# Another choice of the 24 weight pieces that stay on chip between averaging and rounding

### Which function is being tuned?

```python
q, k = l2norm(x @ Wq), l2norm(x @ Wk); v = x @ Wv; a = sigmoid(x @ Wg)     # 8 heads of 128
S = a[..., None] * S + k[..., None] * v[:, :, None, :]; o = einsum('bhkv,bhk->bhv', S, q)
x = layernorm(x + o @ Wo)

def weight_quant(w):
    scale = 1.0 / jnp.clip(jnp.mean(jnp.abs(w)), 1e-05)
    return jnp.clip(jnp.round(w * scale), -1.0, 1.0) / scale
def bitlinear(x, w, b):
    return jnp.einsum('bsd,fd->bsf', act_quant(rmsnorm(x)), weight_quant(w)) + b
h = gelu(bitlinear(x, w1, b1))              # w1 4096 x 1024
x = layernorm(x + bitlinear(h, w2, b2))     # w2 1024 x 4096
```

### What was edited?

The 24 held pieces are chosen in another way. Of the first matrix it is now every fourth piece (0, 4, ..., 28) in blocks 0 to 7, and 1, 2, 5, 6, 9, 10, 13, 14 in blocks 8 to 15, instead of pieces 0 to 15. Of the second matrix it is 32, 36, ..., 60 instead of 32 to 39. The order of averaging follows (held first, then those not held, with the last four held ones of the first matrix after them, and the held ones of the second at the end). The order of rounding is unchanged, 0 to 63. A piece of the second matrix is loaded into a block as soon as the piece of the first in it has been read for rounding.

```diff
-        ORDER_M = list(range(12)) + list(range(16, 32)) + list(range(12, 16)) + list(range(40, 64)) + list(range(32, 40))
-        HELD = {**{i: (i, 16) for i in range(16)}, **{32 + i: (8 + i, 32) for i in range(8)}}
+        HELD1 = [4 * j for j in range(8)] + [4 * j + k for j in range(4) for k in (1, 2)]
+        HELD2 = [32 + 4 * j for j in range(8)]
+        HELD = {**{i: (b, 16) for b, i in enumerate(HELD1)}, **{i: (8 + b, 32) for b, i in enumerate(HELD2)}}
+        ORDER_M = (HELD1[:12] + [i for i in range(32) if i not in HELD] + HELD1[12:]
+                   + [i for i in range(32, 64) if i not in HELD] + HELD2)
...
-        MEAN_V = list(range(MV)) + [i for u in range(NU) for i in mean_on_v(u)]
+        MEAN_V = ORDER_M[:MV] + [i for u in range(NU) for i in mean_on_v(u)]
...
-            for i in range(12):
+            for i in HELD1[:12]:
                 load_hold(i)
             for k in range(6):
                 load_piece(k)
             k = 6
             sp.wait_ge(v_mm, 2 * NTA)
-            for i in range(12, 16):
+            for i in HELD1[12:]:
                 load_hold(i)
...
                 for b in range(8, 16):
-                    if u and TERNS[u - 1] <= b < TERNS[u]:
-                        sp.wait_ge(t_rd, b + 1)
-                        load_hold(24 + b)
+                    if u and TERNS[u - 1] <= HELD1[b] < TERNS[u]:
+                        sp.wait_ge(t_rd, HELD1[b] + 1)
+                        load_hold(HELD2[b - 8])
...
-                mean_v(i)
+                mean_v(ORDER_M[i])
```

### What does the profiler show before the change?

One profiled execution on the slowest core, in us unless ns is written; L12 is line 12 of the kernel. 1 busy time (PEld: TensorE's weight loads), 2 busy tenths in 40 slices (PEclk: granted clock), 3 DMA queues, 4 the chain that ended last, 5 costly groups with the idle time before them and its releaser, 6 DMA issues.

```text
span 905.1 us, 16651 instructions; the slowest of 8 cores (886.3 to 905.1 us)
## 1 busy us (share of the span) xinstructions
PE 822.2 (91%) x4692; PEld 394.4 (44%) x4692; DVE 672.5 (74%) x1327; ACT 492.4 (54%) x838; POOL 186.9 (21%) x234
## 2 busy tenths in 40 slices
PE   2999998899788788678999999999999999999996
PEld 0444545445445444323444444444444444444442
DVE  0006898899799788477887888787878878887872
ACT  0333969999679798324553454436344534444341
POOL 3000455455345354420110011011101100110100
PEclk9999999999999999689999999999999999999999
DMA  8999895788963879973343424332442435033322
GB/s 130 167 226 313 248 239 137 170 176 258 273 125 93 183 216 231 183 213 68 65 90 71 117 47 117 71 85 78 94 94 63 102 73 115 12 82 71 82 42 75
DMA packets 144616, 119.76 MB, mean 132 GB/s; under 512 B 121360, under 2 KB 121488, under 8 KB 143760
## 3 DMA queue, kind: packets, MB, share of 16 engines
q1 hardware_dynamic: 138288, 100.88, 43.2%
q0 software_dynamic: 6240, 17.83, 12.7%
HBM read 96.14 MB, written 12.58 MB: 120 GB/s over the span
## 4 chain that ended last, share of the span: by engine, by line
PE 63%; DMA 11%; DVE 10%; issue 8%; ACT 4%; POOL 1%; DVEq 1%; SPq 0%; ACTq 0%; POOLq 0%
PE pt L686 24%; PE ps L677 24%; PE ps L635 6%; DMA stg<-w2t 4%; PE ps L523 3%; PE pt L523 3%; DMA stg<-w1t 3%; DVE work L964 2%; DMA od<-work 2%; DVE work L1016 2%; DMA tern<-wv 2%; DVE wmp L1032 1%; DMA wts<-od 1%; DVE tern L1051 1%; DVE work L1025 1%
## 5 line engine op out<-in xcount | busy, mean ns | idle before, releaser
L677 PE MATMUL ps<-tern,xT 128*128 128x512 fp8e4 x1024 | 228.1, 382 | 3.8 <-DVE vt L1169 3.8
L677 PEld LDWEIGHTS ps<-tern,xT 128*128 128x128 bf16 x1024 | 100.8, 99 | 126.7 <-issue 7.6
L509 POOL TENSOR_TENSOR work<-work,stg 128x1024 f32<-128x1024 f32 x16 | 37.6, 2353 | 421.7 <-DVE xT L1147 421.7
L1169 DVE SCALAR_TENSOR_TENSOR vt<-ps,scp,stg 128x512 f32<-128x512 f32 x128 | 92.6, 746 | 38.3 <-PE ps L677 38.1
L686 PE MATMUL pt<-tern,vt 128*128 128x512 fp8e4 x512 | 111.8, 379 | 0.0
L886 ACT ACTIVATE vt<-vt 128x1024 f32<-128x1024 f32 x64 | 67.5, 1056 | 45.5 <-DVE vt L1169 45.3
L1175 DVE TENSOR_REDUCE sct<-vt 128x1 f32<-128x1024 f32 x64 | 77.6, 1214 | 0.2 <-ACT vt L886 0.2
L686 PEld LDWEIGHTS pt<-tern,vt 128*128 128x128 bf16 x512 | 50.1, 98 | 60.4
L635 PE MATMUL ps<-xT,wts 128*128 128x512 bf16 x256 | 62.9, 402 | 8.6 <-DMA wts<-od 8.6
L545 PE MATMUL ps<-xT,wts 128*128 128x512 bf16 (+1 forms) x320 | 70.3, 363 | 0.1
L1032 DVE TENSOR_REDUCE wmp<-tern 128x1 f32<-128x1024 f32 x24 | 28.3, 1209 | 55.3 <-DMA tern<-w1t 55.3
(11 more groups left out here) (132 smaller groups left out, 1273.6 us busy)
## 6 DMA issues: line engine op xcount, KB each, us to landing
stg<-w2t SPq DMA_DIRECT2D x48, 512.0 KB, 6.8
stg<-w1t SPq DMA_DIRECT2D x32, 512.0 KB, 8.3
tern<-w1t SPq DMA_DIRECT2D x16, 512.0 KB, 15.8
wts<-xtm SPq DMA_DIRECT2D x16, 512.0 KB, 3.7
xT<-xdm POOLq DMA_DIRECT2D x4, 1024.0 KB, 35.4
od<-work SPq DMA_DIRECT2D x32, 128.0 KB, 5.3
tern<-w2t SPq DMA_DIRECT2D x8, 512.0 KB, 10.9
out<-work SPq DMA_DIRECT2D x8, 512.0 KB, 2.9
```

The lines of the kernel that those rows point to most:

```text
L677: mm = pe.matmul(ps[s % 4][:, 0:512], N1T[t % 2][:, c * 128:(c + 1) * 128], tern[:, c * 4096 + s * 512:c * 4096 + (s + 1) * 512], start=(c ...
L1169: v.scalar_tensor_tensor(HID[:, s * 512:(s + 1) * 512], ps[s % 4][:, 0:512], scp[:, 4 + t:5 + t], B1B[:, s * 512:(s + 1) * 512], ALU.mult, ...
```

### How fast was the old version?

| | us |
|---|---|
| Median of three runs | 900.03 (899.71 to 902.49) |
| The profiled execution, its own time | 907.01 |
| Its span on the slowest core (core 6) | 905.1 |
| Spans of the eight cores | 886.3, 897.9, 888.5, 897.8, 902.3, 894.8, 905.1, 898.8 |
| TensorE busy | 822.2 (91%) |
| VectorE busy | 672.5 (74%) |
| ScalarE busy | 492.4 (54%) |
| DMA, mean over the span | 132 GB/s, 119.76 MB |

### Did it help?

Run time went up by 1.3%.

| | before | after |
|---|---|---|
| Median | 899.87 (899.42 to 902.49, 4 runs) | 912.26 (910.72 to 913.79, 4 runs) |
| Ratio, 95% interval | | 1.0129 (1.0098 to 1.0160) |
| The profiled execution, its own time | 907.01 | 913.79 |
| Its span on the slowest core | 905.1 (core 6) | 911.9 (core 1) |
| DMA bytes | 119.76 MB | 119.76 MB |

The account below looks back on a forecast made before the run. The prediction took uneven weight loads starving a near-limit VectorE in the attention loop, and the late output store, as the bounds; 4 + 1.5 + 2 = 7.5 us off 900.0 gave 892.5 us, range 885 to 899.5.

Parts of the forecast that it names:

- a gain of 2 us, at the end of attention: Store of attention's output, 16.01 us to land: one or two loads fewer in its queue were worth an estimated 2 us.
- VectorE is near its limit in a fed stretch: Attention loop, 320 to 340 us: VectorE was busy 18.99 of 20 us when fed.
- the pair of stretches from 280 to 320 us is uneven: Attention loop: DMA share 0.18 from 280 to 300 us, then 0.97 to 320, where VectorE falls to 13.79 us.
- Evening it gives back 4 us: Attention loop, 300 to 320 us: spreading the loads returns 4 us of the 5.2 us VectorE lacks.
- the deficit of 5.2 us: Attention loop, 300 to 320 us: VectorE's busy time, 13.79 us, against 18.99 us in the fed stretch.
- The full stretch from 220 to 240 us gives 1.5 us: Attention loop, DMA share 1.03: fewer loads there, through earlier reloads and four more first-matrix pieces loaded before, save 1.5 us.
- The loads that move ahead are free: Attention loop before 200 us: loads moved there were given no cost in the sum, only mentioned as a risk.
- the part from 401 us on is changed only by an earlier start: After attention, TensorE is full in every stage; the change reaches there only by an earlier start.
- 904 us as the strongest way to slower: Moved loads before 200 and at 280 to 300 us delay every unit a little, store no sooner; slower by over 0.3%: 0.07.
- the gain of 7.5 us: Whole kernel: the summed saving of 4, 1.5 and 2 us, from 900.0 to 892.5 us.

### Why was the prediction wrong?

The main cause of the slowdown is a transfer that is caught by others where the forecast saw a gain of 2 us, at the end of attention. GpSimd loads the biases (five transfers of 512 KB) when the last pieces have been rounded, and SyncE at nearly the same time issues the second transposed load of attention's output. With the changed pieces the last rounding comes some 3 us earlier against the last unit, and the bias loads, 1.3 to 2.9 us behind the transposed load before, are issued at most 1.0 us behind it, and on two of eight cores with it or ahead. There it takes 16.2 and 12.8 us instead of 5.5 to 9.0 us, and since the kernel's time is that of its slowest core, two such cores are enough. One wait that keeps the biases behind it took the changed kernel from 912.3 to 902.5 us (ratio to before from 1.0129 to 1.0033); forcing them ahead in the kernel before the change gave 915.5 us (1.0184), of which some 3 us are the later issue of the transposed load.

The steps of the forecast, one by one (attention runs as 40 units, and "three units" is the time from the start of one to that of the third behind it, in the mean of the eight cores):

- *VectorE is near its limit in a fed stretch, the pair of stretches from 280 to 320 us is uneven, and the change evens it.* Right: the DMA share went from 0.18 and 0.97 to 0.63 and 0.76.
- *Evening it gives back 4 us.* Mis-sized: the deficit of 5.2 us was one of VectorE's busy time in a 20 us stretch of the slowest core, read as time of the kernel. VectorE got back 1.5 us there, and the three units around it went from 22.8 to 21.5 us. Even this is not clear of noise, as another execution of the same loop as before took 21.3 us.
- *The full stretch from 220 to 240 us gives 1.5 us.* Right in kind and about right in size: the three units there went from 24.1 us, or 23.5 in another execution of the same loop, to 22.2 us. The loads got fewer mostly behind the stretch that was named: the DMA share from 230 to 256 us fell from 0.79 to 0.54, while on the slowest core it was 1.02 from 220 to 240 us as before.
- *The loads that move ahead are free, since the stretch before 200 us has room.* This silent step failed. It was named only as the way to slower, as a small wait in every unit, and it is a large one in a few: the first reloads (pieces of the second matrix loaded into blocks that have been read) now meet the loads of the next head's weights and four more pieces at 160 to 180 us, and those three units went from 20.4 to 23.1 us. These 2.7 us eat most of the 1.9 + 1.3 = 3.2 us won later; against the other execution of the loop before (20.2, 23.5 and 21.3 us) they are 2.9 us, and more than what is won. It comes with the first matrix's part (22.5 us with that alone, 20.2 with the second's alone), and mostly with its earlier reloads: with the bias loads held back and the reloads in their old units it is 21.1 us, and the kernel takes 898.7 us (0.9961) and not 902.5 (1.0033).
- *The store of attention's output, 16 us to landing with TensorE waiting for the transposed load behind it, comes 2 us sooner, and the part from 401 us on is changed only by an earlier start.* The store did land in 12.8 us. The step that failed is the unsaid one that nothing else meets that transposed load: the bias loads follow the last rounding and gained 3.2 us, the transposed load follows the store and gained 1.6 us, and the distance between them was lost. With the order kept by a wait, the end of attention, from the last unit to the first feed-forward matmul, took 38.0 to 41.2 us on the eight cores instead of 40.4 to 46.0, so the 2 us themselves were there. The forecast looked at what a load waits for and not at which other transfers its earlier end sets free.
- *904 us as the strongest way to slower.* It had the right first half and no collision. The measured 912.3 us lies nearly 13 us above the range of 885 to 899.5. With the collision ordered away the changed kernel still took 902.5 us and not 892.5, so the gain of 7.5 us was missing in any case.

The late matmuls also shift the stretches at the lower clock. On the slowest core after, TensorE stood idle for 9.5 us ahead of the second output projection and 5.1 us ahead of the first feed-forward matmul, and the granted clock was then 0.50 from 404 to 410 us, the lower level of 1.2 GHz. Before, it had been idle for 5.35 us ahead of the third output projection; the low stretch fell there, and the feed-forward part began at 1.00. The windows of core 1 after and of core 6 before:

```profile
404.00:410.00 6.00, 5.15 (x13) 1.89 (x14) 4.96 (x11) 0.24 (x2) 0.40 (x1) 0.50 0.47 126
```
```profile
393.00:401.00 8.00, 6.02 (x17) 2.20 (x18) 6.40 (x14) 0.48 (x2) 2.33 (x1) 0.57 0.70 151
401.00:410.00 9.00, 9.00 (x43) 4.11 (x42) 6.97 (x14) 3.33 (x3) 2.35 (x1) 1.00 0.50 117
```

From the first feed-forward matmul to the first of the second matrix it is 40.5 us against 37.6, so 2.9 us went to this start. Against that, the third output projection took 3.61 us at full clock instead of 6.18.

That a transfer from GpSimd can slow one from SyncE at all agrees with the Trainium skill, "DMA: Bandwidth & Descriptors", section "Issuing engines are not separate DMA queues": DMAs of all issuing engines run on the same 16 DMA engines and interleave. The trace agrees: 16.2 us here against 5.5 to 8.7 before.

What parts the late loads from the others without an exception is when the packets of the bias loads start, and not the distance at issue. Of the 64 core executions profiled in the eight kernels, 11 had a transposed load of over 10 us. Ten of them had the bias loads issued with it or ahead, and one had them 1.02 us behind; the other 53, with the biases 0.5 to 3.0 us behind, took at most 9.1 us. By the records of single DMA packets the first bias packet started 0.4 to 3.6 us behind the issue of the transposed load in the 11, and 4.0 to 6.3 us behind it in the 53, where at least 751 of that load's 1,024 packets had already started. In ten of the 11 the matmuls began 0.7 to 1.3 us after the last bias packet started.

What stays open: why GpSimd's first packet follows its issue by 1.3 to 5.2 us, and why small packets that have not started by then are held up so long. Nor is it settled what the last third of a per cent of the changed kernel with ordered loads is. Its profile, of an execution of 899.0 us, shows no later end of the loop than that of the kernel before (the last unit starts at 347.5 us against 350.0 in the mean of the cores), but in another execution of the loop before it starts at 346.2 us.

### What carries over to other kernels?

A load that ends sooner also frees its buffer sooner; before moving loads, list every transfer that starts on that release, and what on the path to the end it will meet. Where a small transfer that a whole engine waits for and a bulk one that has time may start within a microsecond or two of each other from two queues, order them by a semaphore: one wait was worth 1.0% here, though single runs with a late core remained. A deficit of busy time in a stretch is not time of the kernel (of 5.2 us at most 1.5 came back here), and the receiving stretch must be priced too.

### What did the runs show of the hardware?

- A transposed load of 128 x 1024 bf16 from HBM, 5.5 to 9.1 us from issue to its matmuls in this traffic, took 10.1 to 20.1 us when the packets of five 512 KB loads of another queue started within 3.6 us of its issue. The median of the 16 such loads of the kernel was 3.4 to 3.5 us from issue to landing.
- Neighbouring cores do not end together. In the 36 compared runs of the kernel before, the two cores of each of the pairs 0-1, 2-3, 4-5 and 6-7 end 2.5 to 13.4 us apart, 5 us or more in 139 of 144 cases (for example 897.2 and 890.7, 886.4 and 896.3, 895.0 and 884.9, 897.1 and 885.7 in one run), and which of the two is late changes from run to run. The two cores of a pair share the bandwidth of one HBM domain by the Trainium skill, "HBM Reference", section "Specifications (TRN2)"; that this is what parts them is not shown by a run here. In the profile before, the late core of three of the four pairs also takes longer for the three units around 230 to 256 us (23.5 us against 21.4, 25.4 against 22.1, 25.0 against 24.6), and in the fourth it does not (24.8 against 26.4). In a kernel timed by its slowest core the loads' stretches are therefore to be read on several cores.
